# Output product of a top-k layer: eight fp32 matmuls against sixteen fp16 ones over a split input

### Which function is being tuned?

```python
z = x_flat @ ternary_quant(W_syn).T + b_syn          # N = 1024 synapses, D = 256
topv, _ = jax.lax.top_k(z, k)                        # k = 102
hidden = jnp.where(z >= topv[:, -1:], jax.nn.relu(z), 0.0)
out = hidden @ ternary_quant(W_out).T + b_out        # the product that is changed
out = layernorm(x + out, gamma, beta)
```

### What was edited?

The ternary output matrix is kept as fp16 (its raw weights are loaded into space that is free in the opening). The transposed selected values are stored as two fp16 parts: ScalarE writes the high part, VectorE subtracts it from PSUM for the low part (`l0_hlow`), and the output product runs over both parts. In the opening, VectorE bounds the synapse values from the scale and the largest bias and finds a power of two by which scale and bias are multiplied, and which the norm takes out again. The second half of the next synapse product waits for the low part.

```diff
-        t_out = sb("t_out", [P, KN, D])
+        t_out = sb("t_out", [P, KN, D], F16)
-        hT = cut(1024).rearrange("p (k t) -> p k t", k=KN)
+        hT = cut(1024).bitcast(F16).rearrange("p (s k t) -> p s k t", s=2, k=KN)
+        out_raw = w_f32[:, 3, :]
...
-            sp.dma_start(t_out[:], a["w_outT"]...)
+            sp.dma_start(out_raw.rearrange("p (k n) -> p k n", k=KN), a["w_outT"]...)
...
             def l0_z(j):
                     if c == 1:
-                        reached(pe, z_hc, j, 1, 0)
+                        reached(pe, z_hl, j, 1, 0)
...
             def l0_out(j):
-                reached(pe, z_hc, j, 1, 1)
-                for n in range(KN):
-                    ins = mm(bank[:, 3, 0:D], hT[:, n, :], t_out[:, n, :], n == 0, n == KN - 1)
+                reached(pe, z_hl, j, 1, 1)
+                for s in range(2):
+                    for n in range(KN):
+                        ins = mm(bank[:, 3, 0:D], hT[:, s, n, :], t_out[:, n, :], s == 0 and n == 0, s == 1 and n == KN - 1)
...
             def l0_hT(j):
-                copy(hT, bank[:, 5:7, :]).then_inc(z_hc, 1)
+                copy(hT[:, 0, :, :].rearrange("p (b k) t -> p b (k t)", b=2), bank[:, 5:7, :]).then_inc(z_hc, 1)
...
             def l0_zsb(j):
-                    stt(z[...], bank[...], scales[:, 2:3], b_syn[...], ALU.mult, ALU.add)
+                    stt(z[...], bank[...], z_scale, b_syn[...], ALU.mult, ALU.add)
...
+            def l0_hlow(j):
+                reached(dve, z_hc, j, 1, 1)
+                hi, lo = (hT[:, s, :, :].rearrange("p (b k) t -> p b (k t)", b=2) for s in range(2))
+                tt(lo, bank[:, 5:7, :], hi, ALU.subtract).then_inc(z_hl, 1)
...
             def l0_norm(j, part):
-                    stt(norm[:], bank[:, 3, 0:D], scales[:, 3:4], xn_b[:], ALU.mult, ALU.add)
+                    stt(norm[:], bank[:, 3, 0:D], out_scale, xn_b[:], ALU.mult, ALU.add)
...
                     if s == 0 and e == 1:
                         dve.wait_ge(ld_misc, 16 * MISC)
+                        dve.tensor_reduce(b_top, b_syn[:], AX.X, ALU.max, apply_absolute_value=True).then_inc(v_hs, 1)
+                        dve.wait_ge(v_hs, 1)
+                        stt(h_top, scales[:, 2:3], float(D), b_top, ALU.mult, ALU.add).then_inc(v_hs, 1)
+                        dve.wait_ge(v_hs, 2)
+                        ts(h_top, h_top, 2.0 ** -90, None, ALU.max).then_inc(v_hs, 1)
+                        dve.wait_ge(v_hs, 3)
+                        ts(h_pow.bitcast(I32), h_top.bitcast(I32), 0x7F800000, None, ALU.bitwise_and).then_inc(v_hs, 1)
+                        dve.wait_ge(v_hs, 4)
+                        dve.reciprocal(h_inv, h_pow).then_inc(v_hs, 1)
+                        stt(out_scale, h_pow, 1.0 / W_TOP, scales[:, 3:4], ALU.mult, ALU.mult).then_inc(v_hs, 1)
+                        dve.wait_ge(v_hs, 5)
+                        ts(h_up, h_inv, W_TOP, None, ALU.mult).then_inc(v_hs, 1)
+                        dve.wait_ge(v_hs, 7)
+                        tt(z_scale, scales[:, 2:3], h_up, ALU.mult).then_inc(v_hs, 1)
+                        ts(b_syn[:], b_syn[:], h_up, None, ALU.mult).then_inc(v_hs, 1)
+                        dve.wait_ge(v_hs, 9)
                         l0_zsb(0)
...
             l0_hidden(0)
             one_hot(LUT + TOP0_AT, LUT + TOP0_AT + 1)
+            l0_hlow(0)
             w_low(1)
             l0_zsb(1)
...
             def step(i, g):      # VectorE
...
                 some(1)
+                if g == 1 and tile1:
+                    l0_hlow(i + 1)
                 if nxt:
                     unit(dve, c_th, i, g + 1)
                     r = sg[:, (g + 1) % 2, :]
                     stt(r, r, 1.0, bank[:, 4, :], ALU.add, ALU.mult).then_inc(v_sg, 1)
```

More of the change, by code:

```diff
@@ L129, in build @@
         rstd1 = sb("rstd1", [P, TILES])
-        scales = sb("scales", [P, 12])
+        scales = sb("scales", [P, 20])
         s_qk = sb("s_qk", [P, HEADS * M])
@@ L231, in build @@
         tern_tmp = arena[:, 4096:6144]
+        out_raw = w_f32[:, 3, :]
+        b_top, h_top, h_pow, h_inv, z_scale, out_scale, h_up = (scales[:, 12 + n:13 + n] for n in range(7))
         xy_dram = nc.dram_tensor("xy_scratch", (TILES * P, D), F32, kind="Internal").ap()
@@ L299, in build @@
         z_hc = sem("z_hc")
+        z_hl = sem("z_hl")
+        v_hs = sem("v_hs")
         z_out = sem("z_out")
@@ L397, in _ @@
             sp.dma_start(syn_raw, a["w_synT"].rearrange("(k p) n -> p k n", p=P)).then_inc(ld_syn, 16)
-            sp.dma_start(t_out[:], a["w_outT"].rearrange("(k p) n -> p k n", p=P)).then_inc(ld_syn, 16)
+            sp.dma_start(out_raw.rearrange("p (k n) -> p k n", k=KN), a["w_outT"].rearrange("(k p) n -> p k n", p=P)).then_inc(ld_syn, 16)
             sp.dma_start(gate_wT, a["gate_wT"].rearrange("(k p) n -> p k n", p=P)).then_inc(ld_gate, 16)
@@ L1006, in l0_zsb @@
                     reached(dve, z_mm, j, 2, c + 1)
-                    stt(z[:, c * 512:(c + 1) * 512], bank[:, Z_BANKS[c], :], scales[:, 2:3], b_syn[:, c * 512:(c + 1) * 512], ALU.mult, ALU.add).then_inc(z_sb, 1)
+                    stt(z[:, c * 512:(c + 1) * 512], bank[:, Z_BANKS[c], :], z_scale, b_syn[:, c * 512:(c + 1) * 512], ALU.mult, ALU.add).then_inc(z_sb, 1)
             def l0_top(j, steps):
@@ L1040, in l0_norm @@
                     reached(dve, z_x2t, j, 1, 0)
-                    stt(norm[:], bank[:, 3, 0:D], scales[:, 3:4], xn_b[:], ALU.mult, ALU.add).then_inc(z_v, 1)
+                    stt(norm[:], bank[:, 3, 0:D], out_scale, xn_b[:], ALU.mult, ALU.add).then_inc(z_v, 1)
                     reached(dve, z_v, j, VZ, 1)
@@ L1102, in _ @@
             out_flat = t_out[:, :, :].rearrange("p k n -> p (k n)")
+            raw_flat = out_raw
             syn_flat = zbuf[:, :, :].rearrange("p a n -> p (a n)")
             dve.tensor_reduce(scales[:, 0:1], syn_flat, AX.X, ALU.add, apply_absolute_value=True).then_inc(v_tern, 1)
-            dve.tensor_reduce(scales[:, 1:2], out_flat, AX.X, ALU.add, apply_absolute_value=True).then_inc(v_tern, 1)
+            dve.tensor_reduce(scales[:, 1:2], raw_flat, AX.X, ALU.add, apply_absolute_value=True).then_inc(v_tern, 1)
             dve.wait_ge(t_tern, 1)
@@ L1116, in _ @@
             dve.wait_ge(v_tern, 7)
-            ts(tern_tmp, out_flat, scales[:, 7:8], None, ALU.is_lt).then_inc(v_tern, 1)
+            ts(tern_tmp, raw_flat, scales[:, 7:8], None, ALU.is_lt).then_inc(v_tern, 1)
             dve.wait_ge(v_tern, 8)
-            stt(out_flat, out_flat, scales[:, 5:6], tern_tmp, ALU.is_gt, ALU.subtract).then_inc(v_tern, 1)
+            stt(out_flat, raw_flat, scales[:, 5:6], tern_tmp, ALU.is_gt, ALU.subtract).then_inc(v_tern, 1)
             dve.wait_ge(ld_lut, 64)
```

### What did one profiled run look like?

The page is one execution under the profiler, slowest core; times in us unless marked ns, Lnnn a source line. Parts: engine busy times, 40 slices in busy tenths (PEclk is TensorE's granted clock), DMA queues, the critical chain, the costliest instruction groups (busy, mean ns, idle before and its releaser), DMA issues.

```text
span 1606.8 us, 29357 instructions
## 1 busy us (share of the span) xinstructions
PE 1464.2 (91%) x9996; PEld 1042.4 (65%) x9996; DVE 1349.3 (84%) x1991; ACT 575.3 (36%) x1852; POOL 547.0 (34%) x621
## 2 busy tenths in 40 slices
PE   4776699999999999999999999999999999999997
PEld 2333367677677676766776766767667767677775
DVE  8999878889897979888898989798888979797553
ACT  2046333333333333333333332333333333323342
POOL 2103333333334233433333342334333343423231
PEclk9999799999999999999999999999999999999998
DMA  8050000000000000000000000000000000000000
GB/s 315 30 183 4 7 1 8 5 8 0 10 0 10 0 3 7 3 7 3 7 0 10 0 10 0 3 7 3 7 3 7 0 10 0 7 0 4 1 4 4
DMA packets 20303, 27.68 MB, mean 17 GB/s; under 512 B 2277, under 2 KB 18329, under 8 KB 19242
## 3 DMA queue, kind: packets, MB, share of 16 engines
q1 hardware_dynamic: 20266, 27.20, 5.0%
HBM read 23.00 MB, written 4.19 MB: 17 GB/s over the span
## 4 chain that ended last, share of the span: by engine, by line
PE 42%; DVE 33%; issue 16%; ACT 4%; POOL 3%; DVEq 1%; DMA 0%; POOLq 0%; ACTq 0%; SPq 0%
PE bank L485 38%; DVE zbuf L1022 8%; DVE top L1025 5%; DVE arena L1279 2%; DVE arena L1336 2%; DVE zbuf L1033 1%; DVE arena L1396 1%; POOL arena L1512 1%; DVE arena L1278 1%; DVE arena L1135 1%; DVE arena L1385 1%; ACT arena L827 1%; DVE arena L1329 1%; DVE arena L1320 1%; PE bank L509 1%
## 5 line engine op out<-in xcount | busy, mean ns | idle before, releaser
L827 ACT ACTIVATE arena<-bank 128x512 f32<-128x512 f32 (+2 forms) x400 | 205.8, 555 | 793.6 <-PE bank L485 527.4
L485 PE MATMUL bank<-arena 128*128 128x128 f32 (+3 forms) x3072 | 385.6, 283 | 12.7 <-DVE s_qk L1346 7.1
L485 PE MATMUL bank<-w_f,x_f 128*128 128x512 f16 x1536 | 358.8, 384 | 12.1 <-DVE arena L1313 10.6
L485 PEld LDWEIGHTS bank<-arena 128*128 128x128 f32 (+2 forms) x3072 | 325.0, 182 | 63.1 <-issue 26.1
L1511 POOL TENSOR_TENSOR arena<-arena 128x512 f32<-128x512 f32 x64 | 81.3, 1271 | 760.0 <-DVE arena L1279 549.3
L1025 DVE MAX8 top<-zbuf 128x8 f32<-128x1024 f32 x208 | 254.0, 1221 | 18.2 <-DVE zbuf L1022 10.2
L485 PEld LDWEIGHTS bank<-w_f,x_f 128*128 128x128 f16 x1536 | 143.5, 99 | 192.6 <-issue 20.3
L1022 DVE MATCH_REPLACE8 zbuf<-top,zbuf 128x1024 f32<-128x1024 f32 x192 | 231.6, 1206 | 0.0
L485 PE MATMUL bank<-wo,arena 128*128 128x256 f32 x512 | 127.9, 393 | 3.7 <-ACT arena L827 0.7
L1336 DVE RECIPROCAL arena<-csum 128x256 f32<-128x256 f32 x64 | 111.3, 1740 | 0.0
L485 PEld LDWEIGHTS bank<-wo,arena 128*128 128x128 f32 x512 | 93.3, 192 | 23.4 <-ACT arena L827 13.2
(11 more groups left out here) (188 smaller groups left out, 2261.3 us busy)
## 6 DMA issues: line engine op xcount, KB each, us to landing
wo<-in_u SPq DMA_DIRECT2D x4, 512.0 KB, 5.6
x_in<-in_u SPq DMA_DIRECT2D x16, 128.0 KB, 2.0
w_f<-in_wqT SPq DMA_DIRECT2D x2, 1024.0 KB, 6.4
w_f<-in_wvT SPq DMA_DIRECT2D x2, 1024.0 KB, 5.8
xy_scratch<-wo SPq DMA_DIRECT2D x4, 512.0 KB, 10.5
wo<-in_woT SPq DMA_DIRECT2D x1, 2048.0 KB, 8.2
xy_in<-xy_scratch SPq DMA_DIRECT2D x16, 128.0 KB, 2.0
result<-x_in SPq DMA_DIRECT2D x16, 128.0 KB, 1.7
```

The costliest lines, as they stand in the source:

```text
L485: return pe.matmul(o, lhsT, rhs, start=start, stop=stop)
L827: return act.activation(o, i_, ACT.Copy, scale=scale)
```

### What were the times without the change?

| | |
|---|---|
| median of 3 runs | 1610.49 us (1608.55 to 1610.8) |
| the profiled execution | 1608.64 us, span 1606.8 us |
| TensorE matmul busy | 1464.2 us (91%) |
| VectorE busy | 1349.3 us (84%) |
| ScalarE, GpSimd busy | 575.3 us (36%), 547.0 us (34%) |
| chain that ended last | TensorE 42%, VectorE 33%, issue 16% |
| granted TensorE clock | 0.985 of full speed over the run |

### Faster or slower?

Run time stayed within half a per cent, down by 0.26%.

| | before | after |
|---|---|---|
| median of 20 runs each | 1608.86 us (1606.54 to 1611.33) | 1604.20 us (1600.51 to 1610.27) |
| ratio of after to before | | 0.9974, 95% interval 0.9966 to 0.9982 |
| span of the profiled execution | 1606.8 us | 1602.0 us |
| TensorE matmul busy | 1464.2 us | 1442.8 us |
| VectorE busy | 1349.3 us | 1367.9 us |

The change makes the kernel 4.7 us faster, 0.26%: little, but the interval of the ratio leaves out 1. TensorE's busy time fell by 21.4 us, so less than a quarter of that reached the end.

The account below looks back on a forecast made before the run. The prediction took TensorE as the bound, with VectorE close behind. It summed -6.5 us in the tiles and +2 us in the opening to -4.5 us, forecasting 1605.5 us, range 1600.5 to 1611.

Parts of the forecast that it names:

- The product on TensorE: Output product in each tile: sixteen fp16 matmuls at 1.87 us replace eight fp32 ones at 3.62 us, saving 1.75 us.
- The wait: Second half of the synapse product: waits for VectorE's new 1.21 us subtraction, so TensorE stands about 1.25 us more per tile.
- VectorE is not the bound here: Ahead of each tile's norm: VectorE stands idle 3.12 us, so the new subtraction costs it nothing.
- The rival: Follow-up without the subtraction: VectorE becomes the bound, time within 3 us of the changed kernel; no chance given.
- The gain of the pipeline: Tiles 1 to 15: 0.5 us less per tile, 0.43 counted, about 6.5 us in all.
- The opening: Before the pipeline: new VectorE work costs 2 us net; tile 0's 1.2 us subtraction vanishes in the 4.22 us one-hot step.
- the first term: In the opening: VectorE's new reduction, multiplication and seven short dependent operations take an estimated 3.2 us.
- the 2 us: In the opening: what stays of 3.2 us of new VectorE operations after 1.2 us of slack.
- The way in which it would have ended slower: Each tile: wait for the subtraction about 2 us longer, saving gone, opening's 2 to 3 us remain, about 1615 us; chance 0.12.

### Why was the prediction right, and where sizes in it met by luck?

**The main cause.** The kernel is 4.7 us faster because TensorE's output product takes 1.91 us per tile instead of 3.62, and it is no faster than that because TensorE stands about 1.26 us longer per tile, until VectorE has subtracted the high part. What is left is 0.45 us in a steady tile (88.06 us against 88.51), 6.46 us from the norm of tile 1 to that of tile 15, less 1.75 us that the opening took longer in the trace. Both halves were measured by themselves. With the subtraction and TensorE's wait for it put alone into the kernel before, its product still fp32, a tile took 1.26 us more and the kernel 19.2 us more. With the subtraction alone taken out of the changed kernel, a tile took 1.25 us less and the kernel 21 us less. Both runs move VectorE's 1.23 us of work together with the wait; none has the subtraction without TensorE waiting for it. That it is the wait that costs is read from the trace: VectorE stands idle for 0.83 us ahead of the subtraction and for 2.12 us ahead of the norm, and TensorE's next load starts 0.05 us after the subtraction ends.

**The product on TensorE: right.** The prediction took 0.117 us for an fp16 matmul of 256 columns, half of what one of 512 columns took in the kernel before, and 1.87 us for sixteen; they took 1.91. It forecast a saving of 1.75 us, and it was 1.71. The Trainium skill, page "FP8 and Floating Point Precision", section "TensorE Precision Notes", has true fp32 as four passes through the array. This trace agrees: eight fp32 matmuls in 3.62 us are 0.453 us each, 3.8 times the 0.119 of an fp16 one, so that two fp16 products in the place of one fp32 product halve the time (1.91 / 3.62 = 0.53).

**The wait: right.** The prediction added 1.25 us to the wait of the synapse product's second half, from the 1.21 us of another VectorE operation with 1024 elements out of PSUM. The subtraction took 1.23 us, and the load waited 1.57 us where it had waited 0.31.

**VectorE is not the bound here: right.** The prediction said that the subtraction costs VectorE nothing, since it stood idle there. It still stands 2.12 us ahead of the norm with the subtraction in. The rival, that TensorE's saving ran into VectorE, fell twice: without the subtraction the kernel took 1583.22 us, and with eight fp16 matmuls instead of sixteen as well 1570.64 us, 0.86 us per tile less again. Only there was VectorE's idle time ahead of the norm down to 0.54 us in a steady tile and 7.6 us for the whole run, from 45.8 in the kernel before.

**The gain of the pipeline: the right size, in part by luck.** The prediction had 1.75 - 1.25 = 0.5 us per tile, lowered that to 0.43 without giving a reason, and took it fifteen times: 6.5 us. A steady tile gained 0.45 us (1.71 - 1.26), and 6.46 us is the sum of the fourteen periods from tile 1's norm to tile 15's. With 0.5 the forecast would have been 7.5 us.

**The opening: the first term a little too large, and the 2 us met by chance.** The prediction took 3.2 us of new VectorE operations less 1.2 us of slack, which leaves 2 us, and let the subtraction for tile 0 vanish in a one-hot step (VectorE marks where an index list equals one number) that took 4.22 us while GpSimd worked. The nine operations took 3.06 us (68.15 to 71.21 us in the trace), and the stretch around them took 4.80 us, against 3.10 both in the kernel before and with the nine left out: they cost 1.70 us. The changed kernel reached that stretch 0.43 us earlier than the kernel before and lost 0.7 us behind it, where VectorE waited 0.62 us for TensorE at a granted clock of 0.66 (1.00 in the kernel before). So tile 0's norm started 2.00 us later, but by terms that the prediction did not have.

The subtraction did vanish in this trace: VectorE came to the stretched step 4.15 us later than before, the step took 2.07 us instead of 4.22, ended with GpSimd's operation again, and the norm was still only 2.00 us late. With the nine operations left out, tile 0's norm started at 155.37 us, no earlier than with them (155.15). By the time tile 0's values were selected VectorE had already fallen 1.45 us behind the kernel before, from waits of 0.69 and 0.57 us for TensorE at granted clocks of 0.81 and 0.66. The other 0.77 us came behind that: TensorE stood 3.51 us for the subtraction, ran at 0.50 afterwards, and finished tile 0's output product after GpSimd's operation had ended. Why the clock fell at different places in these traces stays open. What the scale costs in the median stays open too: 1603.72 us without it and 1604.20 us with it have overlapping intervals of their ratios.

**The forecast time.** The sum of -4.5 us, taken from the 1610.49 us of the first three runs, gives 1606.0 us and not the 1605.5 that was forecast. Twenty runs put the kernel before at 1608.86 us, 1.6 us lower, so the forecast time lay 1.3 us above the 1604.20 measured while the gain was right within 0.2 us.

**The way in which it would have ended slower: mis-sized.** The prediction put a wait that is 2 us longer in each tile at about 1615 us. With 1.26 us of wait per tile added to the kernel before, all of it came through, and the kernel took 19.2 us more. By that, 2 us in each of 15 tiles would have cost about 30 us, an estimate, and have ended near 1635 us; 1615 us would have taken about 0.6 us per tile.

### What carries over to other kernels?

Splitting an fp32 operand in two fp16 parts halves the matmul, but the low part comes from a chain (copy, then subtract) which TensorE waits for unless it has other work: price both, per tile, from the trace. Here the 1.26 us of waiting ate three quarters of the 1.71 us saved, and all of it came back when the subtraction was taken away. Since the wait is at a bank that the next product writes, the place to look for the rest is which work TensorE could do between the copy and the subtraction; that was not tried here. One candidate: eight of the sixteen new matmuls read only the high part, which is there once ScalarE has copied it, and eight took 1.04 us in the run that had no others.

### What did the runs show of the hardware that was not expected?

The opening differs by some microseconds between traces in which its work is nearly the same, and TensorE's granted clock changes level in it. The clearest case is the run with the wait alone: up to the selection of tile 0's values it does what the kernel before does, and VectorE got there at 141.10 us against 139.39, with a granted clock of 0.77 from 80 to 85 us and 0.69 from 135 to 140 us where the kernel before had 1.00. The start of tile 1's norm was 234.01 us before, 235.76 after, 231.99 without the subtraction, 232.79 without the power of two and 238.87 with the wait alone, while the tile periods in the middle of a trace agree within 0.05 us, but for the one that crosses into the second sequence. The granted clock is the third number from the end of a window's line. The first line is the changed kernel, 0.86, the second is the one without the subtraction, 0.93, in the same stretch:

```profile
185.00:235.00 50.00, 39.14 (x239) 25.75 (x240) 42.34 (x58) 13.57 (x45) 12.43 (x14) 0.86 0.00 1
```

```profile
185.00:235.00 50.00, 40.48 (x274) 28.74 (x274) 43.78 (x62) 16.04 (x51) 13.21 (x16) 0.93 0.00 1
```

In both kernels TensorE had stood for VectorE ahead of the longest low stretch, 5.07 us until 198.61 us in the changed kernel and 4.53 us until 198.92 us without the subtraction. So the 1.75 us by which this change's trace has the longer opening are no evidence by themselves, and the tile periods are what to compare.

VectorE's one-hot step of 1536 elements, 0.55 us when GpSimd is idle, took 4.22 us beside a GpSimd operation of 4.07 us in the kernel before, which had started 0.27 us earlier:

```profile
148.74 4.07 POOL L1479 TENSOR_TENSOR w_f<-w_f 128x2048 f16<-128x2048 f32 x1 [4.13 <-ACT w_f L827]
```

The Trainium skill, page "GPSIMD Engine Reference", section "1. Specifications", says that GpSimd's interfaces to SBUF are shared with VectorE and that some VectorE instructions contend for them; the trace agrees, as the step ends 0.4 us after GpSimd's operation, and does so again in the changed kernel, where it started later and took 2.07 us.
